# Expert tiles of the second layer: rows loaded in 32 by 32 blocks and turned by VectorE

## The diff under test

In the second layer the rows of a tile, without the two last words, are loaded by four transfers. Each fills 32 partitions with 32 by 32 blocks of the tile, in runs of 32 words (128 bytes). One VectorE transpose turns each 32 by 32 block where it stands and writes the input of the hidden layer; the two TensorE transposes and the copy from PSUM are gone there. The two last words of each row (8 bytes) come by a transfer that ScalarE issues, three tiles ahead. The first layer is as it was.

```diff
--- before.py
+++ after.py
@@ -303,6 +303,7 @@
         F_W2 = [t8(FC, D) for _ in range(WB)]
         F_D = [t4(HALVES, ROW) for _ in range(WB)]
         F_C = [t4(HALVES) for _ in range(2)]
+        F_T = [t4(SLOT // 32, 32) for _ in range(WB)]
         F_X = [t4(SLOT) for _ in range(2)]
         F_H = [t4(FC, SLOT) for _ in range(2)]
         F_Y = [t4(HALVES, D) for _ in range(2)]
@@ -388,8 +389,19 @@
         def sp_experts(sp, la):
             f = FF[la]
 
+            def load_blocks(t, q):
+
+                blocks = disp[1][:, 0:D].rearrange("(n j) d -> j n d", j=32)
+                for a in range(P // 32):
+                    sp.dma_start(F_T[q][32 * a:32 * (a + 1), :, :],
+                                 blocks[:, bass.ds(t * (SLOT // 32), SLOT // 32), 32 * a:32 * (a + 1)]
+                                 ).then_inc(rows_in[q], 16)
+
             def load_rows(t, q):
-                at = t if la else sp.value_load(TR[0:1, bass.ds(t, 1)], min_val=0, max_val=E * REGION_TILES + E - 1)
+                if la:
+                    load_blocks(t, q)
+                    return
+                at = sp.value_load(TR[0:1, bass.ds(t, 1)], min_val=0, max_val=E * REGION_TILES + E - 1)
                 sp.dma_start(F_D[q], disp[la].rearrange("(t h p) d -> p (t h) d", h=HALVES, p=P)
                              [:, bass.ds(at * HALVES, HALVES), :]).then_inc(rows_in[q], 16)
 
@@ -1020,7 +1034,25 @@
                         F_H[par][:, c, :], PS[:, 2 + 2 * par + c // 2, (c % 2) * SLOT:(c % 2 + 1) * SLOT],
                         func, bias=F_PAR[par][:, c:c + 1])
                 last.then_inc(f.hid_made, 1)
-            tile_rounds(act, 0, TILES[la], body)
+            def load_tags(t, q):
+
+                if not (isinstance(t, int) and t < WB):
+                    act.wait_ge(f.dst_steps, 3 * (t - WB + 1))
+                act.dma_start(F_D[q][:, :, D:ROW], disp[1].rearrange("(t h p) d -> p (t h) d", h=HALVES, p=P)
+                              [:, bass.ds(t * HALVES, HALVES), D:ROW]).then_inc(rows_in[q], 16)
+
+            def both(t, q, use):
+                body(t, q, use)
+                load_tags(t + WB - 1, (q + WB - 1) % WB)
+            if la == 0:
+                tile_rounds(act, 0, TILES[0], body)
+                return
+            n = TILES[1]
+            for t in range(WB - 1):
+                load_tags(t, t)
+            tile_rounds(act, 0, n - WB + 1, both)
+            for t in range(n - WB + 1, n):
+                body(t, t % WB, t // WB)
 
         def act_combine(act):
             b = CB[1]
@@ -1537,7 +1569,7 @@
 
 
                 kd.at(t)
-                v.wait_ge(rows_in[q], 16 * (LOADS_BEFORE[la][q] + use + 1))
+                v.wait_ge(rows_in[q], 16 * LOADS_BEFORE[la][q] + (80 if la else 16) * (use + 1))
                 if not (isinstance(t, int) and t < WB):
 
                     v.wait_ge((f.y_out0, f.y_out1)[q % 2], 16 * HALVES * (2 * use + q // 2 - 1))
@@ -1565,15 +1597,15 @@
                 v.tensor_copy(F_PAR[par][:, 0:FC], COLS[:, bass.ds(e * FC + C_B1[la], FC)]
                               ).then_inc(f.par_made, 1)
                 destinations(t, q, use)
-                v.wait_ge(f.turned, t + CREDIT + 1)
                 v.wait_ge(f.h_made, t + 1)
                 v.wait_ge(f.par_made, t + 1)
                 ps = PS[:, par, 0:SLOT]
                 if la == 0:
+                    v.wait_ge(f.turned, t + CREDIT + 1)
                     v.tensor_scalar(F_X[par], ps, F_PAR[par][:, FC:FC + 1], F_PAR[par][:, FC + 1:FC + 2],
                                     ALU.mult, ALU.add).then_inc(f.xf_made, 1)
                 else:
-                    v.tensor_copy(F_X[par], ps).then_inc(f.xf_made, 1)
+                    v.transpose(F_X[par], F_T[q].rearrange("p n i -> p (n i)")).then_inc(f.xf_made, 1)
                 return e
 
             def out_bias(e, t, par):
```

## What the kernel has to compute

```python
flat = x.reshape(-1, D)                         # 8192 x 128
topv, topi = lax.top_k(flat @ gate_w + gate_b, 2)
topw = softmax(topv)
for each expert e:                              # F = 512, D = 128
    h = gelu(flat @ w1[e] + b1[e], approximate=False)
    final += (h @ w2[e] + b2[e]) * routing[:, e]
```

## Baseline

| | |
|---|---|
| time, median of 3 runs | 1087.01 us (1086.47 to 1088.29) |
| the profiled execution: its own time | 1081.98 us |
| the profiled execution: its span | 1080.2 us |
| busy share of the span: PE, DVE, POOL, ACT | 80%, 66%, 53%, 42% |
| granted TensorE clock, mean | 0.896 |
| hardware queue: packets, MB | 161612, 115.13 |

### Its profile

One profiled execution on the slowest core, in us unless ns is written; L12 is line 12 of the kernel. 1 busy time (PEld: TensorE's weight loads), 2 busy tenths in 40 slices (PEclk: granted clock), 3 DMA queues, 4 the chain that ended last, 5 costly groups with the idle time before them and its releaser, 6 DMA issues.

```text
span 1080.2 us, 21146 instructions
## 1 busy us (share of the span) xinstructions
PE 867.6 (80%) x5592; PEld 788.8 (73%) x5592; DVE 712.7 (66%) x1863; ACT 458.2 (42%) x960; POOL 575.6 (53%) x582
## 2 busy tenths in 40 slices
PE   3788985999994059579999999994999999999800
PEld 2677874989994049368888888883999999999800
DVE  5588695444441598899999999994344444444358
ACT  4467631444442374214343444442444444444355
POOL 3257574345553751256787888874355555555500
PEclk9899997999998555689999999997999999999955
DMA  7901014667771310111121111133566777776478
GB/s 200 404 31 36 26 46 147 168 201 215 210 209 56 107 39 1 59 40 40 60 69 54 64 59 64 44 96 101 166 208 209 211 216 210 210 210 200 133 214 258
DMA packets 174839, 142.86 MB, mean 132 GB/s; under 512 B 14638, under 2 KB 150540, under 8 KB 173516
## 3 DMA queue, kind: packets, MB, share of 16 engines
q1 hardware_dynamic: 161612, 115.13, 36.2%
q0 software_dynamic: 13184, 27.22, 7.3%
HBM read 90.80 MB, written 43.11 MB: 124 GB/s over the span
## 4 chain that ended last, share of the span: by engine, by line
PE 44%; POOL 17%; DVE 16%; issue 12%; DMA 4%; ACT 3%; POOLq 2%; DVEq 1%; SPq 0%; ACTq 0%
PE PS L750 17%; PE PS L740 17%; POOL disp L430 9%; POOL XN L1910 5%; PE PS L731 2%; PE PS L647 2%; DMA ybuf<-ARENA,DST 2%; POOLq L250 1%; POOL disp L518 1%; PE PS L583 1%; DVE ARENA L1669 1%; DMA ARENA<-ybuf 1%; DVE ARENA L1158 1%; DVE ARENA L1289 1%; DVE ARENA L1302 1%
## 5 line engine op out<-in xcount | busy, mean ns | idle before, releaser
L450 POOL DMA_INDIRECT ybuf<-ARENA,DST x220 | 212.9, 968 | 233.5 <-DVE ARENA L1595 197.7
L1019 ACT ACTIVATE ARENA<-PS,ARENA 128x256 f32<-128x256 f32 x440 | 172.3, 474 | 250.3 <-PE PS L740 213.2
L750 PEld LDWEIGHTS PS<-XN,ARENA 128*128 128x128 f32 x1760 | 213.5, 192 | 5.8
L750 PE MATMUL PS<-XN,ARENA 128*128 128x128 f32 x1760 | 214.2, 275 | 0.0
L740 PE MATMUL PS<-ARENA,XN 128*128 128x256 f32 x880 | 210.9, 383 | 2.6 <-DVE ARENA L1576 1.2
L740 PEld LDWEIGHTS PS<-ARENA,XN 128*128 128x128 f32 x880 | 160.2, 192 | 21.7 <-issue 2.5
L811 PE MATMUL PS<-XN,TOEP 128*128 128x256 f32 x512 | 154.7, 384 | 6.5 <-DVE ARENA L1685 6.5
L430 POOL DMA_INDIRECT disp<-STAGE,POS_ST x128 | 128.9, 1007 | 51.1 <-issue 36.0
L1910 POOL TENSOR_TENSOR XN<-ARENA 128x1024 f32<-128x1024 f32 x48 | 93.7, 1984 | 52.7 <-ACT ARENA L1066 52.2
L812 PEld LDWEIGHTS PS<-XN,TOEP 128*128 128x128 f32 x512 | 98.1, 192 | 13.6
L518 POOL DMA_INDIRECT disp<-STAGE,POS x64 | 64.1, 1002 | 73.9 <-DVE POS L1251 57.3
(11 more groups left out here) (237 smaller groups left out, 1465.5 us busy)
## 6 DMA issues: line engine op xcount, KB each, us to landing
XN<-in_L_ffn_w SPq DMA_DIRECT2D x142, 256.0 KB
XN<-in_L_ffn_W SPq DMA_DIRECT2D x78, 256.0 KB
ARENA<-disp SPq DMA_DIRECT2D x110, 130.0 KB, 2.6
disp<-XN SPq DMA_DIRECT2D x10, 1040.0 KB, 15.4
ARENA<-ybuf SPq DMA_DIRECT2D x32, 256.0 KB, 4.4
X<-in_L_attn_x SPq DMA_DIRECT2D x16, 256.0 KB, 4.0
ARENA<-ybuf SPq DMA_DIRECT2D x8, 512.0 KB, 4.1
ARENA<-XN SPq DMA_DIRECT2D x16, 256.0 KB, 2.3
```

The costliest lines, as they stand in the source:

```text
L450: pool.indirect_dma_start(out=ybuf, out_offset=bass.IndirectOffsetOnAxis(ap=DST[:, q, h:h + 1], axis=0), in_=F_Y[q % 2][:, h, :], in_offse ...
L750: last = pe.matmul(PS[:, 6 + par, h * D:(h + 1) * D], F_H[par][:, c, h * P:(h + 1) * P], F_W2[q][:, c, :], start=(c == 0), stop=(c == FC - 1))
L1019: last = nc.scalar.activation(F_H[par][:, c, :], PS[:, 2 + 2 * par + c // 2, (c % 2) * SLOT:(c % 2 + 1) * SLOT], func, bias=F_PAR[par][:, ...
```

## Forecast, written ahead of the run

The transfer engines were to become the bound at 4.27 us a tile against 3.73 before: 38 us lost over 71 tiles, 54 at 95% busy. Taking 43 us on 1087 gave 1130 us, range 1070 to 1162.

## Timing with the edit

The kernel now needs 1.9% more time.

The changed kernel took 1107.88 us (median of 4 runs, 1106.73 to 1109.26) against 1087.1 us: a ratio of 1.019, 95% interval 1.0173 to 1.0208, so it is 1.9% slower. The profiled execution took 1109.26 us, its span is 1107.5 us.

The account below looks back on a forecast made before the run.

Parts of the forecast that it names:

- too little time of the transfer engines: Second experts: transfers go from 2.64 to 4.27 us a tile, over TensorE's 3.51 and the earlier 3.73, losing 38 us.
- The five issues instead of one fit into the idle time of the two queues.: Issuing a tile's rows and tags in the second experts: four more issues cost nothing, as both queues have idle time.
- The price of a small packet: Row and tag transfers of the second experts: 26 ns a packet whatever its size, so 1280 packets take 2.09 us a tile.
- The other side: Rival: small packets overlap at 15 ns or less, transfers need at most 3.4 us a tile, 1071 us; faster had 0.25.
- The 16 us that the two transposes were to give back: TensorE in the second experts: without transposes 0.22 us a tile goes, leaving 3.51 us; 16 us over 71 tiles.
- A transpose of about the same size.: VectorE in the second experts: a copy of 0.42 us is swapped for a transpose of about that size, within idle time.

## Afterwards

### Why the prediction was wrong

The forecast was 1130 us, in a range of 1070 to 1162, and slower by 43 us; measured were 1107.88 us, slower by 20.8 us. The direction was right by luck: the cause that was forecast, too little time of the transfer engines, was not the one that cost the time.

**The main cause.** SyncE's queue became the bound. It issues six transfers a tile in place of three and needs 3.92 to 3.98 us for one tile, 4.08 us on average with the jump back of its loop every fourth tile; TensorE without its transposes needs 3.51. Before, a tile took 3.75 us on average. The stage of the experts grew by 20.4 us: 0.9 us of it lie ahead of its first hidden-layer matmul, 0.8 us in the first two tiles, and 18.7 us in the 68 tiles behind them (274.4 us against 255.7; the first of these still run faster than the queue's round, from buffers filled ahead). With the row transfer cut into four in the kernel as it was, and nothing else changed, it took 1106.43 us; with the changed kernel's row transfers made one, and as many small packets, it took 1080.72 us.

**"The five issues instead of one fit into the idle time of the two queues."** This is the step that failed: a term that was put at nothing without adding it up. It holds for ScalarE's one added issue, whose queue is not in the chain, and not for SyncE's three. The trace of before had the numbers: an issue 0.35 to 0.38 us long, the next 0.56 us after it (880.45 and 881.01), and a wait for TensorE of 65.7 us in 54 tiles, 1.22 us a tile. That was all the slack. Three more issues at 0.51 us ask for 1.53 us. 3.75 - 1.22 + 1.53 = 4.06 us, and 4.08 were measured. The Trainium skill, DMA: Bandwidth & Descriptors, "Issuing engines are not separate DMA queues", calls the sequencer's time to start a transfer "usually small relative to the DMA itself". Here six such times, with the register work between them, took longer (4.08 us) than TensorE's work (3.51) or the transfers (3.3) of a tile, and the measurement decides. The same page of the Trainium skill, section "Rules for kernel authors", advises one transfer of 128 partitions over two on halves, because the halves share the engines. The runs agree with the advice, by another price: cut in four, the same 256 packets cost 20 us.

**The price of a small packet.** It was put at 26 ns for each of a tile's 1280 small packets, and was about twice too high. It came from a stretch of 0.9 us at a share of 39%, in which the engines worked now and then and a quarter of the packets were of 512 bytes or more; what made a packet longer there no run shows. In steady flow the eight-byte packets took 0.037 x 220 x 16 / 14688 = 8.9 ns. The hardware queue went from 36.5 to 0.681 x 220 x 16 / 54 = 44.4 us of engine time a tile; with 7.4 for the rows as large packets taken off the 36.5, 1024 packets of 128 bytes took 15.3 us, 15 ns each. (The 7.4 us are an estimate, by the mean time of a byte.) So the transfers need 0.811 x 4.08 = 3.3 us a tile, not the 4.27 that were forecast, and they were not the bound: with all the small packets in one issue the kernel took 1080.72 us, with large ones 1078.03.

**The other side: small packets at 15 ns or less, and 1071 us.** This rival was right on the packets (15 ns, 3.3 us a tile where it said 3.4 or less) and wrong on the time, since it too left out SyncE's issues.

**The 16 us that the two transposes were to give back, at 3.51 us a tile.** The transposes are gone, but the full gain came in no run. With the row transfer in one piece and large packets the kernel took 1078.03 us, 8 us less than its 1085.92 of before (median of 14 runs); in the profiled executions the stage is 8.2 us shorter. Two things were not in the sum. The first is TensorE's clock: without the transposes TensorE's first instruction of the stage waits for VectorE. It comes 6.0 us after SyncE's issue of the biases in place of 4.8, after 7.11 us of idle time, and the first 16 matmuls run at a granted clock of 0.50 and take 6.68 us, where the first two sets of eight took 3.05 and 1.89. The first two tiles so take 8.30 us in place of 6.84, which is 1.9 us short of the gain that was counted on. The other 5.5 us are missing in the 68 tiles behind, which take 3.62 us each against 3.76 before. There the chain has waits for the scatter of the result rows, 4.7% where it had 1.4: a tile's destinations wait until the result rows of the fourth tile before it have landed in DRAM, and a shorter round leaves them less time. No run took this wait alone away, so its part is read from the chain and not shown. It is what stands next behind SyncE's queue: with two of the four issues moved to ScalarE, that queue left the chain, the kernel took 1095.51 us, and a third of the chain was waiting for the scatter.

**"A transpose of about the same size."** This step was right: VectorE's transpose took 0.445 us against 0.424 for the copy.

### What to carry to other kernels

Add up the issuing queue of a loop as one adds up an engine: issues times their distance, plus register reads and the loop's jump, against the wait that is left in it before. A queue that waits 1.2 us a round has room for two more issues of half a microsecond, and not for three; and where the change also shortens the round, here by 0.2 us, the wait shrinks by as much. To split one transfer is not free even when packets and bytes stay (20 us here). When a bound is lifted, ask which closed loop (here result, scatter, landing, next tile) comes next. Take the price of a packet from a stretch like the one it will be used in: here a short, mostly idle one gave 26 ns, and the busy one 9 to 15.

### What the runs showed of the hardware

- An issue on SyncE's queue took 0.33 us for 32 partitions and 0.38 for 128, whether it moved 64 or 256 packets in the one and 256 or 1024 in the other, with 0.51 us from start to start within a group. But an issue of 512 packets over 64 partitions took 0.61 us, and the issue behind it 0.47 in place of 0.35; behind the issue of 1024 packets it took 0.44. Why was not found.
- Packets of 128 bytes at a pitch of 520 took about 15 ns of a transfer engine in the changed kernel (about 12 by the two runs with one issue, of which the one with small packets fetched many of them several times), packets of 8 bytes 8.9 ns, against 39 ns for a mixture of 0.70 KB: a fourfold number of packets for the same bytes raised the share of the 16 engines only from 77 to 83%.
- With half of the changed kernel's four row transfers moved to ScalarE's queue, at unchanged packets, the scatter on GpSimd's queue was a third of the chain; with large packets it was still 22.4%, against 4.7% when SyncE issued them all as one. What of it lies in the second queue, in ScalarE's own order of work, or in four transfers in place of one stays open.
- TensorE's granted clock at the start of this stage was 0.50. In the kernel before, where TensorE began with the transposes at 754.13 us, it was 0.85 from 757 us and 1.00 from 759 us. In the run without them and with one large row transfer, where TensorE stood idle for 7.11 us until 760.90, it was 1.00 only from about 767 us, and the first 16 matmuls took 6.68 us.
